# Preparing expert groups at their own width, and finishing a group inside the next group's attention

**Trace summary.** How to read it: one execution, slowest core, us unless ns; L and a number is a source line. 1 busy time by engine, 2 the same in 40 slices (tenths; PEclk the granted TensorE clock), 3 DMA queues, 4 the chain that set the end, 5 groups by cost and what they waited for, 6 DMA issues and landing times.

```text
span 1289.1 us, 21685 instructions
## 1 busy us (share of the span) xinstructions
PE 884.1 (69%) x4681; PEld 391.8 (30%) x4729; DVE 685.6 (53%) x1423; ACT 505.6 (39%) x920; POOL 186.4 (14%) x223
## 2 busy tenths in 40 slices
PE   4675207168778755577768887868777878878876
PEld 2452105022332233334434443232323223222212
DVE  6227884166546145534345565646575764756501
ACT  1213831006446522033315453225342554646373
POOL 6000002000100010014223333121302204020010
PEclk9656757558899866669859999589898999999898
DMA  2000000333210100111322224304130402200001
GB/s 71 1 0 1 0 0 7 37 29 34 25 12 0 26 1 9 27 29 25 41 32 32 30 30 43 38 12 46 21 35 7 50 1 34 21 2 0 2 1 35
DMA packets 49492, 27.19 MB, mean 21 GB/s; under 512 B 16757, under 2 KB 49310, under 8 KB 49438
## 3 DMA queue, kind: packets, MB, share of 16 engines
q1 hardware_dynamic: 47989, 26.04, 16.5%
q10 hardware_dynamic: 1449, 0.40, 0.1%
HBM read 5.30 MB, written 1.05 MB: 5 GB/s over the span
## 4 chain that ended last, share of the span: by engine, by line
PE 49%; DVE 16%; issue 14%; ACT 7%; DVEq 5%; DMA 3%; SPq 2%; POOLq 1%; ACTq 1%; POOL 0%; another core or an unknown queue 0%
PE bank L826 11%; PE bank L773 10%; DVE arena L1526 8%; PE bank L813 7%; PE bank L1014 4%; DMA KS<-arena 3%; PE bank L907 2%; ACT arena L1250 2%; PE bank L742 2%; PE bank L855 2%; PE bank L919 2%; DVEq L1526 2%; DVE arena L1337 1%; PE bank L1026 1%; SPq L385 1%
## 5 line engine op out<-in xcount | busy, mean ns | idle before, releaser
L1526 DVE TENSOR_REDUCE arena<-bank 128x512 f32 (+1 forms) x580 | 371.3, 667 | 157.1 <-PE bank L773 143.0
L1250 ACT ACTIVATE arena<-bank 128x512 f32<-128x512 f32 (+1 forms) x580 | 306.2, 585 | 182.1 <-PE bank L813 163.0
L773 PE MATMUL bank<-KS,QS 125*128 x848 | 245.3, 342 | 109.0 <-DVE arena L1526 80.7
L813 PE MATMUL bank<-QS,KS 128*128 (+1 forms) x690 | 215.2, 354 | 38.9 <-ACT arena L1250 29.4
L826 PE MATMUL bank<-arena 128*9 128x512 f32 (+3 forms) x1440 | 160.0, 522 | 7.9 <-ACT arena L1250 7.6
L773 PEld LDWEIGHTS bank<-KS,QS 125*128 x848 | 85.0, 100 | 240.1 <-issue 212.2
L813 PEld LDWEIGHTS bank<-QS,KS 128*128 (+1 forms) x720 | 66.1, 99 | 209.0 <-issue 165.2
L1014 PE MATMUL bank<-arena 128*128 128x512 bf16 x176 | 62.7, 529 | 24.5 <-issue 24.5
L1241 ACT COPY arena<-bank 128x512 f32 (+3 forms) x80 | 35.2, 441 | 102.7 <-PE bank L826 102.6
L556 POOL COPY arena<-arena 128x576 f32 (+1 forms) x20 | 13.9, 694 | 414.0 <-PE bank L826 404.8
L1566 DVE RECIPROCAL arena<-bank 128x16 f32<-128x16 f32 x53 | 13.4, 253 | 94.5 <-PE bank L855 93.5
(11 more groups left out here) (250 smaller groups left out, 1008.7 us busy)
## 6 DMA issues: line engine op xcount, KB each, us to landing
QS<-arena SPq DMA_DIRECT2D x48, 128.0 KB
KS<-arena SPq DMA_DIRECT2D x24, 128.0 KB
QS<-arena SPq DMA_DIRECT2D x30, 64.0 KB
KS<-arena SPq DMA_DIRECT2D x30, 64.0 KB
QS<-arena SPq DMA_DIRECT2D x12, 96.0 KB
KS<-arena SPq DMA_DIRECT2D x12, 96.0 KB
Wraw<-in_L_ffn_wq_dram SPq DMA_DIRECT2D x17, 64.0 KB, 1.9
Wraw<-in_L_ffn_wk_dram SPq DMA_DIRECT2D x17, 64.0 KB, 1.9
```

The costliest lines, as they stand in the source:

```text
L773: t = nc.tensor.matmul(bank[2 + y % 2][:, j * n:(j + 1) * n], QS[0:MAXR, bass.ds(at + (h * HS + qt * P), P)], KS[0:MAXR, bass.ds(at + h * ...
L813: t = nc.tensor.matmul(s_bank[x % SB][:, jj * N:(jj + 1) * N], KS[:, bass.ds(at + (h * HS + kt * P), P)], QS[:, bass.ds(at + h * HS, N)], ...
L1250: nc.scalar.activation(PB[m % 2][:, i * hp * N:(i + 1) * hp * N], s_bank[x % SB][:, 0:hp * N], ACT.Exp)\
L1526: nc.vector.tensor_reduce(mrun[:, bass.ds(at, mh)], bank[2 + y % 2][:, 0:mh * n].rearrange("p (j k) -> p j k", j=mh), AX.X, ALU.max).then_ ...
```

**Timings so far.**

- median of three runs: 1293.91 us
- profiled execution: time, span: 1290.78 us, 1289.1 us
- TensorE busy: 884.1 us (69%)
- VectorE busy: 685.6 us (53%)
- ScalarE busy: 505.6 us (39%)
- GpSimd busy: 186.4 us (14%)
- mean granted TensorE clock: 0.82
- chain that ended last: TensorE, VectorE, issue: 49%, 16%, 14%

**Computes.**

```python
def _L1_xattn_ref(x, context, ...):            # x (4, 512, 128), context (4, 154, 96), 16 heads of 8
    q, k, v = x @ w_q + b_q, context @ w_k + b_k, context @ w_v + b_v
    weights = softmax(einsum('bqhd,bkhd->bhqk', q, k) * scale)
    return einsum('bhqk,bkhd->bqhd', weights, v).reshape(B, Lq, D) @ w_o + b_o

def _L1_ffn_ref(x, ...):                       # x (4, 512, 128)
    probs = softmax(x @ router_w + router_b)
    _, top2 = top_k(probs, 2)
    for e in range(4):
        member = (top2 == e).any(-1)
        order = argsort(~member, stable=True)  # members first
        xg = take_along_axis(x, order)
        q, k, v = xg @ wq[e] + bq[e], ...
        att = softmax(where(valid_key, einsum('bhqk', q, k) * 0.5, -1e9))
        y = einsum('bhqk,bkhd->bqhd', att, v).reshape(b, s, d) @ wo[e] + bo[e]
        out = out.at[bidx, order].add(wg[..., None] * y)
    return out

x = x + tanh(g_xattn[1]) * _L1_xattn_ref(layernorm(x), ctx_768, ...)
x = x + tanh(g_ffn[1]) * _L1_ffn_ref(layernorm(x), ...)
```

**Patch.** In the preparation of an expert group the gather, the projections and ScalarE's copies now run over the group's own tiles; TensorE's code has a variant for each number of tiles, ScalarE's one for up to two tiles and one for more. The finish of a group (scatter, projection, addition to X) leaves the group's end and stands inside the attention of the next one, behind its third score step (its first where the group has one tile); it uses bank 5, which that attention takes for its second block of heads. The maxima of the next group are issued at four thirds of the pace, so that they end in three quarters of the attention, and where both groups have the same number of tiles (two or more) their turn and the send follow inside the attention too. ScalarE's attention is unrolled in full. The turn of the maxima moves from bank 0 to bank 2.

```diff
+            return hp, 4 // hp, P * tq
+        def last_output(tq):
+            return (0, 1) if tq == 1 else (2, 4)
+        def turn_step(tq, tk):
+            n = 4 * tk * shape_of(tq)[1]
+            x = (3 * n + 3) // 4 + 2
+            return x if x < n - 1 else None
...
-            def attend(g, tq, tk, after=None):
...
+            def attend(g, tq, tk, after=None, finish_last=None, project_last=None):
...
                         pe.wait_ge(s_free, before + (x + 2))
-                    if x == SB - 1:
-                        pe.wait_ge(x_added, groups + 1)
+                    if x == SB - 2:
+                        pe.wait_ge(t_free, pe.snap(n_t) + 2)
...
                 def av(m):
                     cp, kt = m // tk, m % tk
                     if m == 0:
-                        pe.wait_ge(v4_full, groups + 1)
+                        pe.wait_ge(v4_full, begun + 1)
+                    if cp == 1 and kt == 0:
+                        wait_count(pe, x_added, n_g, 1)
...
                     scores(x)
-                    while y * len(steps) < (x + 1) * len(m_steps):
+                    if finish_last and x == f_at:
+                        finish_last()
+                    if project_last and x == p_at:
+                        project_last()
+                    while (same or x >= p_at) and y < len(m_steps) and 3 * y * len(steps) < 4 * (x + 1) * len(m_steps):
                         c, qt, i = m_steps[y]
                         max_bank(before_m, y, m_at, c, qt, i, after[3], after[2])
                         y += 1
                     m, i = steps[x]
                     if m and i == min(2, banks - 1):
                         av(m - 1)
+                    if x == t_at:
+                        turn_maxima()
                 av(4 * tk - 1)
...
-                wait_count(pe, u_kept, n_g, 1)
-                wait_count(pe, x_added, n_g, 1)
...
-            def finish(g, tq, expert):
+            def finish(tq, expert):
                 if expert:
                     pe.wait_ge(t_free, pe.snap(n_t) + 2)
                     pe.reg_add(n_e, n_e, tq)
                     wait_count(pe, gt_built, n_e)
                     for q in range(tq):
-                        t = nc.tensor.matmul(bank[6][:, :], ON[:, q, :], GT[:, q, :], start=(q == 0), stop=(q == tq - 1))
+                        t = nc.tensor.matmul(bank[5][:, :], ON[:, q, :], GT[:, q, :], start=(q == 0), stop=(q == tq - 1))
...
+                            project_out(0, False)
+                attend(b, TB, 2, None if last else (b + 1, TB, 256, 2), finish_last, project_last)
                 turn_out(TB)
                 if not last:
-                    pe.wait_ge(m_free, pe.snap(n_m) + 2)
-                    turn_maxima()
                     with pe.If(b < B - 3):
                         context_prepare()
-                finish(b, TB, False)
-                project_out(b, False)
             with pe.Fori(0, B - 1, 1) as b:
                 context(b, False)
             context(B - 1, True)
...
-            def expert_prepare(which):
+            def expert_prepare(which, w):
+                n = w * P
...
-                        h = nc.tensor.matmul(bank[2][:, :], xr[:, bass.ds(pe.snap(b4 + (r * NT + t)), 1), :].rearrange("p n d -> p (n d)"),
-                                             G[:, t, :], start=(t == 0 and r == 0), stop=(t == TB - 1 and r == 2))
+                        h = nc.tensor.matmul(bank[2][:, 0:n], xr[:, bass.ds(pe.snap(b4 + (r * NT + t)), 1), :].rearrange("p n d -> p (n d)"),
+                                             G[:, t, 0:n], start=(t == 0 and r == 0), stop=(t == TB - 1 and r == 2))
                 h.then_inc(xt_full, 1)
-                for k in range(TB):
+                for k in range(w):
                     for t in range(TB):
...
                 wait_count(pe, w_placed, n_d, 1)
-                nc.tensor.matmul(bank[1][:, :], Wqk[:, 0, :], xT, start=True, stop=True).then_inc(q_full, 1)
-                nc.tensor.matmul(bank[2][:, :], Wqk[:, 1, :], xT, start=True, stop=True).then_inc(k_full, 1)
+                nc.tensor.matmul(bank[1][:, 0:n], Wqk[:, 0, :], xT[:, 0:n], start=True, stop=True).then_inc(q_full, 1)
+                nc.tensor.matmul(bank[2][:, 0:n], Wqk[:, 1, :], xT[:, 0:n], start=True, stop=True).then_inc(k_full, 1)
                 wait_count(pe, info_kept, n_d)
-                for k in range(TB):
+                for k in range(w):
                     h = nc.tensor.matmul(bank[3][:, k * P:(k + 1) * P], xT[:, k * P:(k + 1) * P],
...
+                for w in range(least, TB + 1):
+                    with pe.If(count == w):
+                        expert_prepare(which, w)
             for g in range(2):
-                expert_prepare(first[g])
+                prepare_sized(first[g], counts[g])
                 if g == 0:
...
+            def finish_last(most):
+                for w in range(1, most + 1):
+                    with pe.If(pe.snap(t_last) == w):
+                        finish(w, True)
+            def project_last():
+                with pe.If(pe.snap(t_last) > 0):
+                    project_out(pe.snap(e_last, min_val=0, max_val=E - 1), True)
...
-                    attend(this, v, v, (this + 1, v, v * P, max_shape(v)[0]))
+                    attend(this, v, v, (this + 1, v, v * P, max_shape(v)[0]), lambda: finish_last(v), project_last)
                 else:
                     tnext = tiles(this + 1)
                     for w in [*range(v + 1, TB + 1), 0]:
                         with pe.If(tnext == w):
-                            attend(this, v, v, (this + 1, w, w * P, max_shape(w)[0]) if w else None)
+                            attend(this, v, v, (this + 1, w, w * P, max_shape(w)[0]) if w else None, lambda: finish_last(v),
+                                   project_last)
                 turn_out(v)
-                pe.wait_ge(m_free, pe.snap(n_m) + 2)
-                turn_maxima()
+                if last or turn_step(v, v) is None:
+                    turn_maxima()
                 with pe.If(this < NG - 3):
-                    expert_prepare(group_at((this + 3) % NG))
-                finish(this, v, True)
-                project_out(pe.snap(group_at(this) % E), True)
+                    prepare_sized(group_at((this + 3) % NG), tiles((this + 3) % NG), v)
+                pe.reg_mov(t_last, v)
+                pe.reg_mov(e_last, pe.snap(group_at(this) % E))
                 pe.reg_add(g, g, 1)
             for v in range(1, TB + 1):
...
-                        one_pass(it * blocks)
+                x = 0
+                for m in range(4 * tk):
...
+                            keep_output(m // tk - 1)
+                        if x == turn_step(tq, tk):
+                            keep_next()
+                        x += 1
+                keep_output(3)
+                act.reg_add(a_s, a_s, x)
+                act.reg_add(a_mac, a_mac, 4 * tk)
                 act.reg_add(a_t, a_t, tq)
             def keep_tokens():
                 act.reg_add(a_u, a_u, 1)
...
-                    .then_inc(k_kept, 1)
+                def keep(n):
+                    keep_x(n)
+                    keep_queries(SCALE_E, bqk[:, 0, bass.ds(e, 1)], n=n)
+                    wait_count(act, k_full, a_d)
+                    nc.scalar.activation(kf[:, 0:n], bank[2][:, 0:n], ACT.Identity, bias=bqk[:, 1, bass.ds(e, 1)])
+                    nc.scalar.activation(kp[:, 0, 0:n], bank[2][:, 0:n], ACT.Identity, bias=bqk[:, 1, bass.ds(e, 1)])\
+                        .then_inc(k_kept, 1)
+                with act.If(tiles < 3):
+                    keep(S // 2)
+                with act.Else():
+                    keep(S)
...
+                        if turn_step(v, v) is None:
+                            keep_maxima()
+                        else:
+                            with act.If(tnext != v):
+                                keep_maxima()
                 with act.If(g < NG - 3):
                     expert_prepare((g + 3) % NG)
-                keep_tokens()
+            keep_tokens()
         @block.vector
...
                         with dve.Fori(0, w, 1) as q:
                             base = dve.snap(v_m)
                             for y in range(per):
                                 bank_max(y, base, dve.snap(q * H + c * 4 + mh * y, min_val=0, max_val=TB * H - mh))
                             dve.reg_add(v_m, v_m, per)
+                    heads(0)
+                    if then:
+                        then()
+                    with dve.Fori(1, 4, 1) as c:
+                        heads(c)
             def max_end(first=False):
...
                     max_end()
+                else:
+                    add_out(b - 1, gates[:, 1:2])
                 normalise_out(TB, None)
                 if not last:
                     with dve.If(b < B - 3):
                         feed_context((b + 3) % B)
```

(109 more changed lines are left out.)

56 lines of the change are left out of this document (32 added, 24 removed).

**Effect.** The edit cost 7.2% of the run time.

The changed kernel takes 1385.66 us (median of four runs, 1382.62 to 1387.89) against 1293.22 us for the kernel before in the same comparison: a ratio of 1.0724, 95% interval 1.0687 to 1.0761, 92.4 us slower. Narrow preparation, the finish inside the attention and the maxima ahead were meant to take work off the boundaries between groups, and the boundaries did get shorter. In the expert groups attention got longer by over three times as much.

A forecast was written before the change was run, and what follows sets the result against it. The prediction took four-tile attention to be paced by the next group's maxima on VectorE. Preparation 22 us and finish with maxima 27 us gained, minus 16 for code variants, gave 33 us less: 1261 us, range 1230 to 1292.

The forecast's parts named there:

- The step that failed: Finish and maxima by group size: four-tile groups lose 9 us in all; context gain 9, one- and two-tile 25, three-tile 2.
- 27 us less for finish and maxima together: Forecast's term for moving the finish and the maxima into attention, summed over context and expert groups: 27 us gained.
- 63 us against 56: Four-tile attention with maxima ahead: twelve blocks of 4.4 us and four of 2.5 make 63 us, against 56.
- some 4 us of starved reductions: Finish inside attention: it still occupies TensorE and starves VectorE's reductions for some 4 us; the boundary keeps about 6 of 15.
- 22 us on the path: Narrow preparation of one-, two- and three-tile groups: 34 us saved, about 22 of it on the path.
- 1 us a group for more variants to branch over: Cost of more code variants to branch over at each group: 1 us a group, 16 us in all.
- one place of 8.22 us of "issue": Idle place in the chain behind a group's attention, 8.22 us, taken as a sign that branching over code already costs time.
- The way to the other side: Score-operand fills (14.58 us wait) absorb shorter preparations and branches cost 3 us a group: 1300 us; slower overall given 0.13.

**Why the prediction was wrong.**

Forecast were 33 us less; measured were 92 us more. Taken one behind the other, the runs give: narrow preparation 7.8 us less (1284.9), ScalarE's unrolled attention with the changed banks and waits 23.5 more (1308.4), the finish inside the attention 9.5 more (1317.9), the maxima ahead 67.8 more (1385.7). The order matters, since the last two make each other dearer.

**The maxima ahead are the main cause.** Putting only the pace and the turn of the maxima back took the changed kernel from 1385.7 to 1317.9 us, and the faster pace as the only edit took the kernel before from 1292.9 to 1341.1. In a four-tile group attention was already paced by VectorE's reductions: four without a gap in 2.69 of each 3.52 us. TensorE runs its matmuls here in the order of the code and has two banks for the maxima, so when it issues more of them it waits for VectorE and the scores stand behind them (in the changed kernel a matmul of the maxima waits 0.92 us for VectorE at 1151.81 us, and the score step written behind it follows at 1152.16): a block of four score steps went from 3.52 to about 4.4 us. The reductions are no fewer and no faster, and the last quarter then runs without them while VectorE stands idle, 11.57 us in one group of the changed kernel. The boundaries gave little of this back. In the expert groups the pace alone made attention 52.2 us longer and the boundaries 18.6 shorter; pace and turn, put onto the changed kernel without them, made attention 86.3 us longer and the boundaries 27.4 shorter. The turn was not tried by itself. Without the finish inside, pace and turn together cost 47.6 us (1308.4 to 1356.0), about what the pace alone cost the kernel before, so little is left for it there.

**The step that failed** is the one that confined this loss to the four-tile groups: "So four-tile groups lose about 3 us each, 9 in all, while the context groups ... gain 9, the one- and two-tile groups about 25 together by the shed waits, the three-tile ones 2." This sum, 27 us less for finish and maxima together, measured 77 us more (1308.4 to 1385.7). The size of the pace in a four-tile group was right: 63 us against 56 had been worked out, 7 more, and the pace alone took such a group's attention from 60.4 to 67.3 us. But it works in every group that reduces maxima beside its attention. With the pace alone a two-tile attention went from 15.0 to 18.0 us and the two three-tile ones together from 93.8 to 102.5 us; the first expert group started 12 us later (570.0 against 558.1) behind the context groups. Instead of gaining, the two-tile groups that another two-tile group follows lost 26 us of the change's total (119.8 to 145.5 us from start to start), and the three four-tile groups that such a one follows lost 28.3 instead of 9.

**The finish inside the attention** was charged with some 4 us of starved reductions in each group, against a boundary that would shed it. The runs show a plain exchange: put onto the kernel with both parts back, it made the 16 attentions of the expert groups 48.1 us longer (471.1 to 519.2) and their 15 boundaries 47.9 us shorter (281.7 to 233.8), so nothing of it was hidden; the first expert group started 9 us later (545.0 against 535.9), behind the context groups. The forecast also reckoned the two parts one by one. With the maxima at the old pace the finish inside cost 9.5 us, with the maxima ahead 29.7 (1385.7 against 1356.0 with the finish put back). A two-tile attention takes about 15 us without either, 17.2 with the finish, 18.0 with the maxima ahead and 25.6 with both. Part of that may be the lower granted clock that is told at the end; no run separates it. The late opening of the attention shows the same: in the three four-tile groups that another one follows, the first weighted sums came 4.8 to 5.6 us after the first score before, and 14.5 to 16.4 after the change. With finish and maxima both put back it is still 8.0 to 10.3 us, because ScalarE's first exponentials are late; with the finish alone inside 9.8 to 10.9, with the maxima alone ahead 8.0 to 10.8. Only the two together add 4 to 8 us more.

**The narrow preparation** was put at 22 us on the path. Alone it gave 7.8: the gather became 19.3 us shorter, but TensorE's idle time before it, in which it waits for nothing that the profile shows, rose from 24.5 to 35.6 us; why it rose stays open. The direction was right and the size too large. In the changed kernel it is worth 33 us by one run with full width (1419.0).

**The code** was charged with 1 us a group for more variants to branch over, 16 in all, on the strength of one place of 8.22 us of "issue" in the chain before. That place was misread: it is idle time of GpSimd, which by the timeline waits for ScalarE's copies of the preparation, while TensorE works on beside it.

```profile
765.67 1.16 POOL L524 TENSOR_TENSOR arena<-arena 128x512 f32<-128x512 f32 x1 [8.50 <-ACT arena L1216]
```

The larger price was on ScalarE, whose attention the change unrolled in full, and this was not seen. With finish and maxima put back, instruction loads on one queue are 95 packets instead of 18, and ScalarE stood still for 48.0 us in six places before its copy of the gathered x, 11.9 us in the longest, and for 33.9 us in nine places before its exponentials, 8.4 in the longest. This stage costs 23.5 us net by the medians; in the two profiled executions, 29.7 us apart, it is 44.5 more from the first expert group on and 14.9 less ahead of it. The part of the changed banks and waits in it stays open. The Trainium skill (Runtime: NRT & Kernel Launch, section "Instruction fetch mechanics") says that a taken branch to code outside the pages at hand waits for a fetch. The trace fits this, with 7.06 and 2.99 us of such idle time on the chain between two one-tile groups, but it does not show which packet was waited for. The page adds that kernels therefore prefer full unrolling where possible; in these runs the unrolled code came with a gain where all groups have one shape, and with a loss where a branch must still leap over the unrolled bodies.

**The way to the other side** that had been named, fills of the score operands absorbing the gain, is not what turned the sign: the 14.58 us wait for a fill in the chain before has no counterpart after, where the longest such wait of the expert layer is 3.19 us. With the narrow preparation alone, however, the chain still holds a wait of 14.40 us for a fill, so it may have a part in the small size of that gain; no run separates it.

**What to carry to other kernels.**

Before issuing a side task earlier, ask which engine paces the loop: if it is the one that the side task uses, a faster issue moves no work away, it delays the main task in front of it and leaves that engine idle at the end. Work moved from a gap into a pipelined loop is free only as far as the loop's buffers hold work for the other engines, here at most two banks of 0.7 us for VectorE and four of 0.6 for ScalarE, against a matmul group of 5.4 us. And try the parts of a combined change one by one, and together: one part here gained 7.8 us and was buried under three that lost, and two of these cost more together than apart.

**What the runs showed that was not expected.**

The moved finish also ran slower, since TensorE was granted a lower clock in most of the places to which it moved. Before, the scatter of a four-tile group behind a full-width preparation took 3.60 us at the higher level (2.4 GHz; granted clock 1.00). Inside the next attention it took 5.39 us in one group, with a granted clock of 0.68 in this stretch, part of it at the lower level (1.2 GHz); in the 3.9 us ahead of it TensorE had been busy for 1.9. The lower clock is not tied to the new place: the kernel before had a scatter of 5.61 us behind a boundary without a preparation, at 0.65, and with the maxima back at the old pace the one inside the attention took 3.69 us in the same group. In two-tile groups it was 1.88 us before and 3.25 to 3.78 after. In all, its matmuls went from 38.6 to 61.4 us. A one-tile attention was granted 1.00 of the clock before (the one at 583 us) and 0.76 after (at 573 us).

Unrolling ScalarE's attention cut both ways: with finish and maxima at their old places the context groups, all of one shape, came out 15 us earlier, and the expert groups, chosen among four shapes by branches, took 44.5 us longer. It also, by itself or with the changed banks and waits, put off the first weighted sums of a four-tile attention by 3 to 5 us, which the timeline of the full change alone would have put down to the finish.
